# Last stage of a graph and expert network: expert weights read in place, expert sum and residual as TensorE products, normalising on ScalarE

**Profiler page.** How to read it: one execution, slowest core, us unless ns; L and a number is a source line. 1 busy time by engine, 2 the same in 40 slices (tenths; PEclk the granted TensorE clock), 3 DMA queues, 4 the chain that set the end, 5 groups by cost and what they waited for, 6 DMA issues and landing times.

```text
span 975.7 us, 24640 instructions
## 1 busy us (share of the span) xinstructions
PE 838.9 (86%) x8140; PEld 494.3 (51%) x8140; DVE 796.6 (82%) x2694; ACT 367.9 (38%) x752; POOL 304.2 (31%) x335
## 2 busy tenths in 40 slices
PE   2899999996999999999999999999973587666662
PEld 1566666663444444445444444444432476655562
DVE  4688888876578888998888988898775589999996
ACT  2677777775222232222322223222212243333330
POOL 3566666651001011010110101101010146666676
PEclk9999999996999999999999999999995699999996
DMA  3811111000000000000000000000000577777771
GB/s 95 213 34 32 32 32 32 16 2 1 1 1 1 1 2 1 0 0 0 0 0 0 0 0 0 0 0 0 0 1 0 226 286 294 290 280 280 279 281 33
DMA packets 63161, 66.98 MB, mean 69 GB/s; under 512 B 13660, under 2 KB 38148, under 8 KB 63112
## 3 DMA queue, kind: packets, MB, share of 16 engines
q1 hardware_dynamic: 52928, 48.77, 14.8%
q10 hardware_dynamic: 10184, 17.57, 4.7%
HBM read 11.80 MB, written 4.19 MB: 16 GB/s over the span
## 4 chain that ended last, share of the span: by engine, by line
PE 69%; DVE 13%; issue 8%; ACT 3%; POOL 2%; DMA 2%; DVEq 2%; SPq 1%; ACTq 0%; POOLq 0%
PE PS L1311 35%; PE PS L1194 8%; PE PS L1195 6%; PE PS L1196 6%; PE PS L1307 4%; PE PS L1253 2%; PE PS L1244 2%; DVE WORK L819 2%; DVE WORK L1170 2%; DVE WORK L1178 1%; PE PS L1277 1%; DVE WORK L808 1%; DVE WORK L856 1%; PE PS L1321 1%; DVE WORK L1146 1%
## 5 line engine op out<-in xcount | busy, mean ns | idle before, releaser
L1311 PE MATMUL PS<-WEXP,WORK 128*128 128x512 f16 x1536 | 348.3, 384 | 0.0
L476 POOL TENSOR_TENSOR WORK<-WORK,NEGH 128x4 f32<-128x4 f32 (+1 forms) x144 | 117.1, 817 | 564.7 <-DVE WORK L814 487.6
L1311 PEld LDWEIGHTS PS<-WEXP,WORK 128*128 128x128 f16 x1536 | 146.4, 99 | 198.1 <-issue 35.2
L977 DVE SCALAR_TENSOR_TENSOR WORK<-PS,WORK 128x128 f32<-128x128 f32 x384 | 104.6, 342 | 0.0
L682 ACT ACTIVATE WORK<-PS,FB 128x512 f32<-128x512 f32 x64 | 43.4, 678 | 155.0 <-PE PS L1196 155.0
L1405 PE MATMUL PS<-CHOSEN,EBIAS 128*128 (+1 forms) x192 | 43.4, 282 | 62.7 <-DVE WORK L1178 35.4
L755 ACT ACTIVATE WORK<-PS 128x512 f32<-128x512 f32 x64 | 38.2, 597 | 122.7 <-PE PS L1196 121.6
L547 POOL TENSOR_TENSOR WORK<-WORK 128x256 f16<-128x256 f32 x64 | 49.1, 767 | 81.6 <-ACT WORK L757 81.1
L819 DVE TENSOR_SCALAR WORK<-X,WORK 128x128 f32 (+1 forms) x256 | 71.7, 343 | 3.2 <-POOL WORK L476 3.0
L808 DVE BATCH_NORM_STATS2 WORK<-X 128x6 f32 (+1 forms) x256 | 55.4, 278 | 12.3 <-DMA WORK<-adj 10.9
L977 DVE SCALAR_TENSOR_TENSOR WORK<-PS,WORK,X 128x128 f32<-128x128 f32 x64 | 22.5, 351 | 50.0 <-PE PS L1311 49.0
(11 more groups left out here) (235 smaller groups left out, 2267.1 us busy)
## 6 DMA issues: line engine op xcount, KB each, us to landing
WEXP<-WEXP SPq DMA_DIRECT2D x64, 256.0 KB, 3.0
WEXP<-WEXP ACTq DMA_DIRECT2D x32, 256.0 KB, 2.7
WORK<-WEXP SPq DMA_DIRECT2D x32, 256.0 KB, 3.0
SLOT<-WEXP SPq DMA_DIRECT2D x32, 256.0 KB, 3.0
X<-x SPq DMA_DIRECT2D x16, 256.0 KB, 2.8
WORK<-WEXP ACTq DMA_DIRECT2D x16, 256.0 KB, 2.5
SLOT<-WEXP ACTq DMA_DIRECT2D x16, 256.0 KB, 2.3
out<-WORK SPq DMA_DIRECT2D x16, 256.0 KB, 2.9
```

The lines of the kernel that those rows point to most:

```text
L476: nc.gpsimd.tensor_tensor(dst, src, NEGH[:, 0:k], ALU.pow).then_inc(s_out, 1)
L977: ins = nc.vector.scalar_tensor_tensor(sum_e, y, gate, x_tile(g)(t) if e == 0 else sum_e, ALU.mult, ALU.add)
L1311: last = nc.tensor.matmul(y[k], lhs[:, c, s], WEXP[:, 2 * c + k, w * PIECE:(w + 1) * PIECE], start=False, stop=(c == CH - 1 and lhs is hl))
```

**Timings so far.**

| what | before |
|---|---|
| time, median of 3 runs | 976.41 us |
| the profiled execution's span | 975.7 us |
| TensorE busy | 838.9 us (86%) |
| VectorE busy | 796.6 us (82%) |
| ScalarE busy | 367.9 us (38%) |
| GpSimd busy | 304.2 us (31%) |
| main DMA queue | 48.77 MB |
| HBM read, written | 11.80 MB, 4.19 MB |

**Reference program.**

```python
x = x + gnn0(layernorm(x), adj)
x = x + ffn0(layernorm(x))
x = x + gnn1(layernorm(x), adj)
n = layernorm(x)                                 # 8192 rows of 128
w = router(mean over the nodes of n)             # 128 graphs x 8 experts
top_w, top_i = top_k(w, 2); top_w = softmax(top_w)
h = gelu(n @ W1[e] + b1[e])                      # 128 -> 256, per expert
y = h @ W2[e] + b2[e]                            # 256 -> 128
x = x + layer_norm(sum over the two experts of top_w * y + n, gamma, beta)
```

**Modification.** The weight slots, their transfers and copies go. Stage R packs the experts of two tiles into one integer (three bits for each); TensorE loads it into a register and takes each expert out by a shift and a mask, and its products read the weights at that address in place. ScalarE's float32 Gelu writes to PSUM, and VectorE makes the whole low part from there. The weighted outputs of the two experts stay apart: TensorE adds them, turned back to rows, and the residual (the stored high and low parts of n) by four matmuls against identity matrices. VectorE takes the statistics from PSUM, and ScalarE normalises from PSUM with scale and bias. The lags between the steps change accordingly: TensorE's order is now output product of n-2, hidden product of n, sum of n-3.

```diff
@@ -190,7 +190,8 @@
...
         MEANT = sb("MEANT", [P, GRAPHS])
-        IDX = sb("IDX", [P, 2 * TOPK, TILES], I32)
+        IDX = sb("IDX", [P, TILES // 2], I32)
+        IDENT16 = sb("IDENT16", [P, P], F16)
...
         WORK = sb("WORK", [P, WORK_WORDS])
@@ -283,24 +284,19 @@
-        SLOT = [v.rearrange("p (k w) -> p k w", k=2 * TOPK)
-                for v in (WEXP[:, 0:4].rearrange("p a b -> p (a b)"), WEXP[:, 4:8].rearrange("p a b -> p (a b)"),
-                          WORK[:, 0:2048].bitcast(F16), SLOT3[:].bitcast(F16))]
-        d = Carve(WORK[:, 2048:])
-        D_G = [d.take(WIDE) for _ in range(2)]
+        d = Carve(WORK[:, :])
         D_GH = [d.take(FCH, 2 * TOPK, NODES, dt=F16) for _ in range(4)]
         D_GL = [d.take(FCH, 2 * TOPK, NODES, dt=F16) for _ in range(4)]
-        D_WEIGHTED = [d.take(2, TOPK, NODES) for _ in range(2)]
-        D_SUM = [d.take(2, NODES) for _ in range(2)]
-        D_RES = d.take(PER, D)
+        D_WEIGHTED = [d.take(TOPK, 2, NODES) for _ in range(2)]
         D_NORM = [d.take(PER, D) for _ in range(2)]
         D_XB = [d.take(PER, D) for _ in range(2)]
         D_O = [d.take(PER, D) for _ in range(2)]
         NORM["D"] = dict(st=d.take(PER, 6), mv=d.take(PER, 2), ve=d.take(PER), rs=d.take(PER))
...
+        D_NB = d.take(PER)
...
@@ -309,9 +305,11 @@
         R_GAP, R_EGAP = r.take(1), r.take(1)
         R_FIRST, R_SECOND = r.take(1), r.take(1)
         R_NUMBERS = r.take(4)
-        R_DIAG = r.take(4, P)
+        R_PACK = r.take(1)
+        R_EVEN = r.take(TILES)
+        R_DIAG = r.take(3, P)
         R_ONEHOT = r.take(TOPK, P)
-        assert 2048 + d.at + r.at <= WORK_WORDS
+        assert d.at + r.at <= WORK_WORDS
...
-        def experts_of(g, k, kind):
-            return nc.values_load_multi_w_load_instructions(
-                IDX[0:1, k, bass.ds(g.n * PER, PER)], engines=[kind],
-                min_val=0, max_val=EXPERTS - 1, skip_runtime_bounds_check_because="stage R clamps them")[1]
+        def expert_pair(p):
+            return nc.values_load(IDX[0:1, p], engines=[mybir.EngineType.PE], min_val=0, max_val=EXPERTS ** 8 - 1,
+                                  skip_runtime_bounds_check_because="each expert is three bits of it")
+        def expert_of(packed, t, k):
+            return (packed >> (3 * (t % 2 * 2 * TOPK + k))) & (EXPERTS - 1)
         def expert_weights(e):
             return WEXP[:, bass.ds(e + L1_PIECE, 1), :].rearrange("p a b -> p (a b)")
-        def fetch_expert(eng, g, t, k, e):
-            reached(eng, DD["y"], g.tile(t) - 3)
-            eng.dma_start(SLOT[t][:, k], expert_weights(e)).then_inc(fetched[t], 16)
...
@@ -435,17 +426,10 @@
             sp.wait_ge(R["go"], 1)
             def d_body(g):
-                if g.live():
-                    experts = [experts_of(g, k, mybir.EngineType.SP) for k in range(2)]
-                    for t in range(PER):
-                        for k in range(2):
-                            fetch_expert(sp, g, t, k, experts[k][t])
-                dn = g.plus(-3)
-                if dn.live():
-                    sp.wait_ge(DD["out"], dn.n + 1)
-                    sp.dma_start(out_view[:, bass.ds(dn.n * PER, PER), :], D_O[dn.parity]).then_inc(store[dn.parity], 16)
-            over_groups(sp, d_body, 4, 3)
+                sp.wait_ge(DD["out"], g.n + 1)
+                sp.dma_start(out_view[:, bass.ds(g.n * PER, PER), :], D_O[g.parity]).then_inc(store[g.parity], 16)
+            over_groups(sp, d_body, 2, 0)
...
-            def d_lo(g, t):
-                n = g.tile(t)
-                pool.wait_ge(DD["hi"], n + 1)
-                reached(pool, DD["y"], n - 3)
-                nc.gpsimd.tensor_tensor(D_GL[t].rearrange("p a b c -> p (a b c)")[:, LO_DVE:], D_G[t % 2][:, LO_DVE:],
-                                        D_GH[t].rearrange("p a b c -> p (a b c)")[:, LO_DVE:], ALU.subtract).then_inc(DD["lo_pool"], 1)
...
-                for t in range(PER):
-                    g1, t1 = behind(g, t, 1)
-                    if g1.live():
-                        d_lo(g1, t1)
-                    if t == 0 and g.plus(-3).live():
-                        d_gamma(g.plus(-3))
-                    if t == 1 and g.plus(-3).live():
-                        d_sum(g.plus(-3))
-                    if t == 2 and g.plus(-2).live():
-                        ln_power(g.plus(-2), "D", DD)
-                    if t == 3 and g.plus(-2).live():
-                        d_beta(g.plus(-2))
-            over_groups(pool, d_body, 5, 3)
+                d_beta(g)
+                ln_power(g, "D", DD)
+                d_gamma(g)
+                d_sum(g)
+            over_groups(pool, d_body, 2, 0)
...
+            def d_norm(g):
+                act.wait_ge(DD["nb"], g.n + 1)
+                act.wait_ge(DD["rstd"], g.n + 1)
+                act.wait_ge(DD["sum"], g.tile(PER))
+                reached(act, DD["out"], g.n - 1)
+                for t in range(PER):
+                    last = nc.scalar.activation(D_NORM[g.parity][:, t], PS[:, 4 + g.parity, t * D:(t + 1) * D], ACT.Identity,
+                                                bias=D_NB[:, t:t + 1], scale=NORM["D"]["rs"][:, t:t + 1])
+                last.then_inc(DD["norm"], 1)
             def d_body(g):
-                if g.live():
-                    experts = experts_of(g, 2, mybir.EngineType.Activation)
                 for t in range(PER):
                     if g.live():
-                        fetch_expert(act, g, t, 2, experts[t])
-                    g2, t2 = behind(g, t, 2)
-                    if g2.live():
-                        n = g2.tile(t2)
+                        n = g.tile(t)
                         act.wait_ge(DD["h"], n + 1)
-                        reached(act, DD["lo_pool"], n - 1)
-                        reached(act, DD["lo_dve"], n - 1)
-                        nc.scalar.activation(D_G[t2 % 2], PS[:, t2 % 2, :], ACT.Gelu, scale=UNSCALE)
+                        reached(act, DD["lo"], n - 1)
+                        nc.scalar.activation(PS[:, 6 + t % 2, :], PS[:, t % 2, :], ACT.Gelu, scale=UNSCALE)
                         reached(act, DD["y"], n - 3)
-                        nc.scalar.activation(D_GH[t2].rearrange("p a b c -> p (a b c)"), PS[:, t2 % 2, :], ACT.Gelu, scale=UNSCALE).then_inc(DD["hi"], 1)
-            over_groups(act, d_body, 2, 1)
+                        nc.scalar.activation(D_GH[t].rearrange("p a b c -> p (a b c)"), PS[:, t % 2, :], ACT.Gelu, scale=UNSCALE).then_inc(DD["hi"], 1)
+                    if t == 1 and g.plus(-2).live():
+                        d_norm(g.plus(-2))
+            over_groups(act, d_body, 4, 2)
...
             then(nc.vector.tensor_copy(R_NUMBERS[:, 0:2], R_TOPI[:, 0:2]))
+            then(nc.vector.scalar_tensor_tensor(R_PACK, R_NUMBERS[:, 1:2], float(EXPERTS), R_NUMBERS[:, 0:1], ALU.mult, ALU.add))
+            nc.vector.tensor_scalar(R_DIAG[:, 0], IDENT[:], R_PACK, None, ALU.mult)
             for q in range(TOPK):
-                nc.vector.tensor_scalar(R_DIAG[:, q], IDENT[:], R_NUMBERS[:, q:q + 1], None, ALU.mult)
                 for at in (0, LO_ROW):
                     last = nc.vector.tensor_scalar(R_ONEHOT[:, q, at:at + EXPERTS], RIOTA[:], R_NUMBERS[:, q:q + 1], float(EXPERTS), ALU.add, ALU.is_equal)
@@ -1123,66 +1103,61 @@
             then(nc.vector.tensor_tensor(R_SECOND, R_EGAP, R_FIRST, ALU.mult))
             nc.vector.tensor_scalar(R_NUMBERS[:, 2:3], R_FIRST, UNSCALE, None, ALU.mult)
             then(nc.vector.tensor_scalar(R_NUMBERS[:, 3:4], R_SECOND, UNSCALE, None, ALU.mult))
-            for q in range(TOPK, 2 * TOPK):
-                last = nc.vector.tensor_scalar(R_DIAG[:, q], IDENT[:], R_NUMBERS[:, q:q + 1], None, ALU.mult)
+            for q in range(TOPK):
+                last = nc.vector.tensor_scalar(R_DIAG[:, 1 + q], IDENT[:], R_NUMBERS[:, TOPK + q:TOPK + q + 1], None, ALU.mult)
             last.then_inc(R["diagonal"], 1)
             dve.wait_ge(R["rows"], 1)
-            nc.vector.tensor_scalar(IDX[:].rearrange("p (b q) t -> p t b q", q=TOPK), PS[:, 2, 0:TOPK * P].rearrange("p (q t b) -> p t b q", q=TOPK, b=2), 0.0, float(EXPERTS - 1), ALU.max, ALU.min)
+            one_tile = PS[:, 2, 0:P].rearrange("p (t b) -> p t b", b=2)
+            then(nc.vector.tensor_scalar(R_EVEN, one_tile[:, :, 0], 0.0, float(EXPERTS ** 2 - 1), ALU.max, ALU.min))
+            then(nc.vector.scalar_tensor_tensor(R_EVEN, one_tile[:, :, 1], float(EXPERTS ** 2), R_EVEN, ALU.mult, ALU.add))
+            two_tiles = R_EVEN.rearrange("p (t b) -> p t b", b=2)
+            nc.vector.scalar_tensor_tensor(IDX[:], two_tiles[:, :, 1], float(EXPERTS ** 4), two_tiles[:, :, 0], ALU.mult, ALU.add)
             nc.vector.tensor_copy(CHOSEN[:].rearrange("p t (b q) -> p t b q", q=TOPK),
                                   PS[:, 3, 0:TOPK * P].rearrange("p (q t b) -> p t b q", q=TOPK, b=2)).then_inc(R["go"], 1)
             dve.wait_ge(R["rows"], 2)
```

(139 more changed lines are left out.)

**Outcome.** Change in run time: +22.1%.

The kernel after takes 1192.68 us (median of four runs, 1191.88 to 1194.28) beside 976.91 us before: a ratio of 1.2207, 95% interval 1.2181 to 1.2232. It is 216 us slower, and all of that lies in the last stage.

The account below looks back on a forecast made before the run. TensorE was taken to become the limit in the last stage: 2.6 us of own work plus 0.1 us visible register operations, 2.7 us a tile against 3.04; 64 tiles save about 22 us, giving 954 us, range 928 to 985.

Parts of the forecast that it names:

- VectorE set the pace before and is relieved: Last stage: VectorE, busy 28.59 of 30 us before, should fall to about 1.6 to 2.0 us a tile.
- the weight copy: Last stage, VectorE: the change takes away this copy, 0.62 us a tile.
- TensorE becomes the limit: Last stage: TensorE's work rises from about 2.11 to 2.6 us a tile and sets the pace.
- the four products of the sum: Last stage, TensorE: two float32 and two float16 products replace one float32 transpose, about 0.5 us more a tile.
- the register operations: TensorE's sequencer, last stage: eight expert picks a tile, 0.44 to 1.32 us, mostly hidden under products, about 0.1 us visible.
- The way to the slower side: Last stage: sequencer does not run ahead, a tile takes 3.4 us, about 999 us in all; slower had chance 0.21.
- Start of the stage: Last stage: its start, like its end, was taken as nearly unchanged.

**Why the prediction was wrong.**

**The main cause of the outcome, 1192.68 us in place of 976.91, is the address operations on TensorE's sequencer**, on which its register operations are recorded. Each of a tile's 32 different weight addresses takes one such operation, and each sets the pace back by 0.126 us: halving their number, with the picks, the register loads and the count of matmuls unchanged, took the kernel from 1192.68 to 1062.83 us (one run). The 0.24 to 0.25 us of a product with two new addresses says the same. 32 x 0.126 is 4.0 us of a tile's 6.7 us. With the expert numbers as constants, neither such an operation nor a pick or a register load is left and the kernel takes 931.67 us. With one expert for the four pairs of a tile (8 addresses and 2 picks) it takes 967.2 us, though weights are still read at register addresses. The in-place reading put alone into the kernel before takes 1178.28 us against 976.65.

**Right: VectorE set the pace before and is relieved.** Its busy time fell from 28.59 us of 30 to 18.36 us with constant experts, though 12.8 tiles (30 / 2.34) now pass where 9.9 (30 / 3.04) did: 1.4 us a tile. 1.6 to 2.0 had been forecast. (The forecast's 0.62 us for the weight copy is the mean of 23 of the 47 copies between 800 and 940 us; all 47 average 0.59.)

**Right in kind: TensorE becomes the limit.** Its own work was put at 2.6 us a tile with the four products of the sum; it is 2.34 us, as the kernel with constant experts shows, with TensorE busy for 30.00 of 30 us. With the weights fetched into slots again and the rest of the change kept, the kernel takes 950.47 us, near the 954 us forecast for all of it; but that forecast had the register addresses in place of the slots, so this agreement speaks for the other terms alone, and the start of the stage differs too (below).

**The step that failed: the register operations were put at 0.44 to 1.32 us a tile and expected "to run ahead under the products", with 0.1 us visible.** Three things were wrong in it. The number: one to three operations for each of eight picks, 8 to 24 in all, where the trace has 42, because each pick serves four weight addresses (two column blocks, high and low part) and each of them costs an operation of its own, 32 beside some 10 shifts and masks. The price: 0.055 us, an operation's recorded duration, where the pace shows 0.126. And the overlap: the sequencer can stay ahead only while its work for a tile is less than the matrix array's. With constant experts it is: TensorE is busy without a gap, and the loop's branch leaves hardly a mark on the 2.34 us step. With 32 addresses the sequencer needs 6.7 us against 2.34, and in the stretch followed around 904.5 us its lead is gone after three products.

What else the sequencer does can be read from the steps of the kernel after. A group's second tile takes 6.71 us with eight picks and its third 5.71 with four, because the picks of two tiles before are still in registers there (about 18 shifts and masks recorded against about 10), so a pick costs about 0.25 us. The register loads, the loop's branch and some further register operations put 1.4 to 2.2 us more on a group's first tile (8.11 and 8.92 us in turn, against 6.7). As an estimate per tile: 4.0 us of addresses, 1.5 us of picks (six on the average), 0.4 us at the group starts, and by difference some 0.8 us for all the rest, 6.7 us in all.

On the price: the Trainium skill, in "Perfetto Trace Analysis", section "Sequencer-only Instruction (DRAIN, etc)", says that the profiler reports only the execution of such an instruction and leaves out the semaphore wait before it and the semaphore propagation behind it. This trace agrees that the recorded duration is not the whole cost, 0.046 to 0.051 us recorded beside 0.126 us of pace; no run here shows that semaphores make the difference. How much of it is the operation itself and how much the instruction behind it that uses the register was not taken apart.

**The way to the slower side was named rightly but priced too low.** It was that the sequencer does not run ahead and a tile takes 3.4 us, for about 999 us, and it stood at a chance of about one in five; it was 6.7 us.

**The lower granted clock goes with the slowdown and is not its cause.** It averages 0.66 between 820 and 850 us in the kernel after, 0.61 with the in-place reading alone, and 1.00 when the experts are constants, with the same products. A product with two new addresses takes 0.24 to 0.25 us at either level, and a group's third tile 5.74 us at an average of 0.50 as at 0.79, for they wait for the sequencer.

**Start of the stage: taken as unchanged, and it moved a little.** Without the weight transfers the first products of the stage start earlier: the matmuls that add the biases, which come first, start at 759.8 us with constant experts and at 760.8 us in the kernel after, but at 767.1 us with slots put back and at 767.0 us before. These 7 us are part of the 19 us between the kernel with constant experts and the one with slots; the rest was not followed up.

**What to carry to other kernels.**

An address in a register is not free because the data is already there: count the different addresses that one engine's instructions need per step, price them by the pace of a run and not by their recorded duration, and set the sum of the sequencer's operations beside the engine's own work, for here the larger one set the step. Where many short instructions share a register-chosen operand, a copy by DMA to a place known at compile time moves that work to queues that have time, or the choice has to be made once for many instructions: here eight addresses and two picks a tile in place of 32 and eight gave 967.2 us in place of 1192.68, with the choice of the other three experts left out. Keep independent parts of a change apart; 26 us of gain stood behind a loss of 242.

**What the runs showed of the hardware that was not expected.**

A register operation that makes a weight address between matmuls costs 0.126 us of pace and is recorded with 0.046 to 0.051 us. A matmul that uses the same weight address again pays nothing: it follows after 0.03 us, at full clock.

TensorE's busy time went up (20.86 to 26.68 us of 30) while its matmuls went from 532 to 252: a busy share near 90% here is a starved engine, since each matmul is counted for about 0.2 us however far apart they start. The count of instructions in a window tells the two apart.

The granted clock averaged 0.66 from 820 to 850 us in the kernel after, where TensorE was recorded as idle for 3.3 us, and 1.00 in the kernel before, where it was idle for 9.1 us. With the same products back to back it was 1.00 too. So a high recorded busy share did not go with the higher clock level here; what decides the level was not taken apart.
